# Graph attention on one core: 20, 16 and 20 dense tiles a layer, tile steps one slot later, scatters inside a later unit

**Profile.** How to read it: one execution, slowest core, us unless ns; L and a number is a source line. 1 busy time by engine, 2 the same in 40 slices (tenths; PEclk the granted TensorE clock), 3 DMA queues, 4 the chain that set the end, 5 groups by cost and what they waited for, 6 DMA issues and landing times. The chain is left out here.

```text
span 5708.6 us, 51241 instructions
## 1 busy us (share of the span) xinstructions
PE 2272.2 (40%) x11409; PEld 1534.9 (27%) x11605; DVE 3316.2 (58%) x8619; ACT 2165.2 (38%) x4543; POOL 3555.3 (62%) x3677
## 2 busy tenths in 40 slices
PE   3333332176676734556565366767640000000000
PEld 1111110055454522434444244545430000000000
DVE  5888887377777747878787476666641121122122
ACT  6666663055555524455455144545530000000000
POOL 0000001777777767777777677777777777777776
PEclk7666665588888865767676578878875555555555
DMA  8888883533333343333333433333323222222222
GB/s 342 330 330 328 328 326 123 133 77 79 77 78 78 76 98 72 72 72 74 74 72 73 96 76 78 78 77 78 78 68 57 59 58 59 60 60 60 60 61 55
DMA packets 292751, 646.01 MB, mean 113 GB/s; under 512 B 88818, under 2 KB 214518, under 8 KB 284319
## 3 DMA queue, kind: packets, MB, share of 16 engines
q0 software_dynamic: 120064, 261.12, 21.1%
q1 hardware_dynamic: 126368, 335.60, 16.6%
q10 hardware_dynamic: 46088, 46.68, 2.4%
HBM read 569.26 MB, written 73.85 MB: 113 GB/s over the span
## 5 line engine op out<-in xcount | busy, mean ns | idle before, releaser
L870 POOL DMA_INDIRECT region<-table,region x2217 | 2164.1, 976 | 684.2 <-issue 676.8
L918 POOL DMA_INDIRECT region<-table,region x1073 | 1022.0, 952 | 328.8 <-issue 326.6
L1246 PE MATMUL banks<-region,eq_or_turned 128*128 128x128 f32 x5632 | 959.0, 326 | 346.3 <-ACT eq_or_turned L1107 278.8
L1246 PEld LDWEIGHTS banks<-region,eq_or_turned 128*128 128x128 f32 x5632 | 846.6, 232 | 490.6 <-ACT eq_or_turned L1107 431.4
L1685 DVE TENSOR_REDUCE agg<-region 128x128 f32<-128x2176 f32 (+15 forms) x64 | 265.6, 4151 | 1153.1 <-DMA region<-table,region 1153.1
L843 POOL DMA_INDIRECT sorted_records<-region,rank_u x64 | 63.9, 998 | 990.4 <-DVE rank_u L1452 971.2
L1107 ACT ACTIVATE eq_or_turned<-banks 128x512 f32<-128x512 f32 x704 | 413.5, 593 | 519.6 <-PE banks L1234 516.6
L1535 DVE TENSOR_REDUCE agg<-region 128x128 f32<-128x2176 f32 (+10 forms) x148 | 564.5, 3814 | 0.9
L1147 ACT ACTIVATE region<-row 128x128 f32<-128x128 f32 x64 | 19.8, 309 | 1394.3 <-DMA row<-kept 1394.3
L1234 PE MATMUL banks<-ident,region 128*128 128x128 f32 x2816 | 514.0, 320 | 49.8 <-DVE region L1626 49.6
L1602 DVE CUSTOM_DVE_ANT_0 region<-banks,region 128x512 f32<-128x512 f32 x704 | 480.6, 683 | 65.6 <-ACT region L1078 60.8
(11 more groups left out here) (181 smaller groups left out, 3290.3 us busy)
## 6 DMA issues: line engine op xcount, KB each, us to landing
region<-adj SPq DMA_DIRECT2D x64, 4096.0 KB, 12.7
region<-table,region POOLq DMA_INDIRECT x3290, 2.6
kept<-new ACTq DMA_DIRECT2D x192, 130.0 KB, 2.4
row<-kept SPq DMA_DIRECT2D x192, 130.0 KB, 2.1
codes<-row ACTq DMA_DIRECT2D x64, 256.0 KB, 7.4
region<-table SPq DMA_DIRECT2D x3, 4224.0 KB, 20.8
row<-sorted_records SPq DMA_DIRECT2D x64, 129.0 KB
region<-kept SPq DMA_DIRECT2D x100, 65.0 KB
```

The lines of the kernel that those rows point to most:

```text
L870: nc.gpsimd.indirect_dma_start(gath[x_.g][:, k, :], None, table[x_.l], bass.IndirectOffsetOnAxis(idx_all[:, x_.n, k:k + 1], 0)).then_inc(g ...
L918: nc.gpsimd.indirect_dma_start(gath_last[n % 2][:, k, :], None, table[3], bass.IndirectOffsetOnAxis(idx_all[:, n, k:k + 1], 0)).then_inc(g ...
L1246: last = nc.tensor.matmul(acc_ps, w_eT[:, q % 2, j * P:(j + 1) * P], w_h[:, 4 * c + j, 0:F], start=(c == 0 and j == 0), stop=(c == QUADS - ...
```

**Old kernel.**

| what | value |
|---|---|
| time, median of 3 runs | 5707.68 us (5705.56 to 5711.87) |
| the profiled execution: its time, its span | 5710.32 us, 5708.6 us |
| busy, share of the span | GpSimd 62%, VectorE 58%, TensorE matmul 40%, ScalarE 38%, weight load 27% |
| last layer, 1073 gathers (L918) | 1022.0 us busy, 326.6 us between issues |
| scatters (L863), 192 | 1.005 us median, 56.1 us between issues |
| weighting a gathered tile (L1529), summing it (L1535), VectorE | 2.267 and 3.814 us mean |
| VectorE waits for gathered rows (L1490), three layers | 606.7 us, 115 times |
| GpSimd waits for another engine's last result of a layer (L863), three layers | at most 8.9 us at once |

**Computes.**

```python
h = relu(layernorm(x));  x = x + gat0(h)       # h@W, e = leaky(s_i + t_j), masked softmax, att @ h, elu
h = relu(layernorm(x));  x = x + gat1(h)       # the same, weights under 1e-4 set to 0, times the row's degree
h = relu(layernorm(x));  x = x + gat2(h)       # without W, without elu
h = relu(layernorm(x));  x = x + max over neighbours of h
```

**Change tried.** Four more tiles are dense in each of layers 0 to 2. Scores are made up to three chunks ahead (`banked`) instead of one or two slots ahead. Most steps of a tile are placed one to four slots later, in a new order inside the slot. GpSimd scatters the rows up to unit u - 3 after the first six gathers of unit u, where it scattered those up to u - 2 after all of them. `chunks_to` sums the chunks of the slots before k.

```diff
-    ND = (16, 12, 16)
+    ND = (20, 16, 20)
+    FIRST = 6
-    pace = [16 * (ND[l] + 0.85) / (last_unit_slot(l) - LATER[l] - 5) for l in range(3)]
+    pace = [16 * (ND[l] + 0.85) / (last_unit_slot(l) - LATER[l] - 4) for l in range(3)]
-        return k if k % SLOTS_A_UNIT in (4, 5, 0) else k + (4 - k) % SLOTS_A_UNIT
+        return k if k % SLOTS_A_UNIT in (5, 0, 1) else k + (5 - k) % SLOTS_A_UNIT
-    slots_of = [max(last_unit_slot(l) + 3, input_slot(l, ND[l] - 1) + 7) for l in range(3)]
+    slots_of = [max(last_unit_slot(l) + 7, input_slot(l, ND[l] - 1) + 10) for l in range(3)]
+    BANKS = 3
+    def banked(l, k):
+        last = CHUNKS * ND[l]
+        return range(min(last, chunks_to[l][k - 1] + BANKS) if k else 0, min(last, chunks_to[l][k] + BANKS))
...
 # GpSimd
-                        gather(Gathered(l, u))
+                        x_ = Gathered(l, u)
+                        gather(x_, range(min(FIRST, x_.cap)))
+                        upto = row_no[l]["gathered", u - 3] + 1 if u > 2 else 0
+                        for y_ in order[out_to:upto]:
+                            scatter(y_)
+                        out_to = max(out_to, upto)
+                        gather(x_, range(FIRST, x_.cap))
...
-                        upto = row_no[l]["gathered", u - 2] + 1 if u > 1 else 0
-                        for x_ in order[out_to:upto]:
-                            scatter(x_)
...
 # TensorE (ScalarE's steep the same way, over banked(l, k), first in its slot)
-                    hide_and_add(l, k + 2)
-                    for x_ in (row_at(l, k, 6), wide_at(l, k, 4)):
+                    hide_and_add(l, k)
+                    for x_ in (row_at(l, k, 10), wide_at(l, k, 7)):
                             row_multiply(x_)
-                    for x_ in (row_at(l, k, 5), wide_at(l, k, 3)):
+                    for x_ in (row_at(l, k, 9), wide_at(l, k, 6)):
                             row_transpose(x_)
...
 # ScalarE: probabilities 0 -> 1, row_exp 2/0 -> 4/1, rstd 3/1 -> 6/3, features 4/2 -> 8/5,
 #          turned 5/3 -> 9/6, product 6/4 -> 10/7, keep_row 8/6 -> 12/9 (row_at / wide_at); these now come
 #          before exponentials, signs and copies in the slot
...
 # VectorE
-                if wide_at(l, k, 0):
-                    wide_input(wide_at(l, k, 0))
                 if row_at(l, k, 0):
                     attention(row_at(l, k, 0))
                 score(l, k)
                 if l == 1:
                     threshold(l, k + 1)
...
+                if row_at(l, k, 5):
+                    residual(row_at(l, k, 5), agg[:], rsum[:])
+                done = wide_at(l, k, 0)
+                if done:
+                    wide_input(done)
+                done = wide_at(l, k, 0 if l == 2 else 2)
+                if done:
+                    residual(done, acc_ps, wide_factor(done))
...
-                for x_ in (row_at(l, k, 7), wide_at(l, k, 5)):
+                for x_ in (row_at(l, k, 11), wide_at(l, k, 8)):
                         mark(x_)
-                if row_at(l, k, 1):
-                    weigh(row_at(l, k, 1))
-                if row_at(l, k, 2):
-                    aggregate(row_at(l, k, 2))
-                for x_ in (row_at(l, k, 4), wide_at(l, k, 2)):
+                for x_ in (row_at(l, k, 7), wide_at(l, k, 4)):
                         normalise(x_)
+                if row_at(l, k, 2):
+                    weigh(row_at(l, k, 2))
+                if row_at(l, k, 3):
+                    aggregate(row_at(l, k, 3))
```

More of the change, by code:

```diff
@@ L129, in build @@
     inputs_in = [{input_slot(l, a): a for a in range(ND[l])} for l in range(3)]
-    slots_of = [max(last_unit_slot(l) + 3, input_slot(l, ND[l] - 1) + 7) for l in range(3)]
+    slots_of = [max(last_unit_slot(l) + 7, input_slot(l, ND[l] - 1) + 10) for l in range(3)]
+    chunks_to = [[sum(len(chunks_in[l].get(j, ())) for j in range(k)) for k in range(slots_of[l] + 2)] for l in range(3)]
+    BANKS = 3
+    def banked(l, k):
+        last = CHUNKS * ND[l]
+        return range(min(last, chunks_to[l][k - 1] + BANKS) if k else 0, min(last, chunks_to[l][k] + BANKS))
     rows_done = []
@@ L135, in build @@
         for k in range(slots_of[l]):
+            if k % SLOTS_A_UNIT == 5 and k < last_unit_slot(l):
+                rows.append(("gathered", k // SLOTS_A_UNIT))
             if k in inputs_in[l]:
                 rows.append(("wide", inputs_in[l][k]))
-            if k % SLOTS_A_UNIT == 2 and k < last_unit_slot(l):
-                rows.append(("gathered", k // SLOTS_A_UNIT))
         assert len(rows) == T
@@ L693, in mark_unattendable @@
             dve.wait_ge(row_done, rows_after(1, t))
+            at_least(dve, tflag_done, t)
             nc.vector.tensor_scalar(hzero[:], hsum[:, b:b + 1], 0.0, FAR, ALU.is_equal, ALU.mult).then_inc(hzero_done, 1)
@@ L783, in _ @@
                     for k in range(slots_of[l]):
-                        done = wide_at(l, k, 1)
+                        done = wide_at(l, k, 2)
                         if done and done.a + 1 < ND[l]:
@@ L787, in _ @@
                             load_row(Wide(l, done.a + 1), row_in)
-                        before = row_at(l, k, 2)
+                        before = row_at(l, k, 3)
                         if before and before.u + 3 < NS[l]:
@@ L791, in _ @@
                             load_own(Gathered(l, before.u + 3))
-                        before = row_at(l, k, 3)
+                        before = row_at(l, k, 5)
                         if before and before.u + 2 < NS[l]:
@@ L864, in scatter, with gather @@
                                                  new[:, b, F:XW], None).then_inc(tab_out[b], 16)
-                def gather(x_):
+                def gather(x_, slots):
                     at_least(pool, agg_done, x_.s - 2)
-                    for k in range(x_.cap):
+                    for k in slots:
                         nc.gpsimd.indirect_dma_start(
@@ L899, in _ @@
                                 gather_codes(Wide(l, a))
-                        upto = row_no[l]["gathered", u - 2] + 1 if u > 1 else 0
-                        for x_ in order[out_to:upto]:
-                            scatter(x_)
-                        out_to = max(out_to, upto)
                     for x_ in order[out_to:]:
@@ L1071, in steep @@
                 def steep(l, k):
-                    for a, c in chunks_in[l].get(k, ()):
-                        x_ = Wide(l, a)
+                    for n in banked(l, k):
+                        x_, c = Wide(l, n // CHUNKS), n % CHUNKS
                         n = CHUNKS * x_.d + c
@@ L1077, in steep @@
                         at_least(act, w_turned, QUADS * (x_.d - 2) + c + 1)
-                        nc.scalar.activation(scores[x_.o][:, c * GRP:(c + 1) * GRP], z_ps[n % 3], ACT.Relu,
+                        nc.scalar.activation(scores[x_.o][:, c * GRP:(c + 1) * GRP], z_ps[n % BANKS], ACT.Relu,
                                              scale=1.0 / SLOPE - 1.0).then_inc(relu_ready, 1)
@@ L1109, in slot @@
                 def slot(l, k):
-                    for x_ in (row_at(l, k, 8), wide_at(l, k, 6)):
+                    steep(l, k)
+                    if row_at(l, k, 1):
+                        probabilities(row_at(l, k, 1))
+                    for x_ in (row_at(l, k, 4), wide_at(l, k, 1)):
+                        if x_:
+                            row_exp(x_)
+                    for x_ in (row_at(l, k, 6), wide_at(l, k, 3)):
+                        if x_:
+                            node_act_rstd(act, x_.b, x_.m)
+                    for x_ in (row_at(l, k, 9), wide_at(l, k, 6)):
+                        if x_:
+                            row_turned(x_)
+                    for x_ in (row_at(l, k, 10), wide_at(l, k, 7)):
+                        if x_:
+                            row_product(x_)
+                    for x_ in (row_at(l, k, 8), wide_at(l, k, 5)):
+                        if x_:
+                            row_features(x_)
+                    for x_ in (row_at(l, k, 12), wide_at(l, k, 9)):
                         if x_:
                             keep_row(x_)
-                    steep(l, k + 1)
-                    if row_at(l, k, 0):
-                        probabilities(row_at(l, k, 0))
-                    for x_ in (row_at(l, k, 6), wide_at(l, k, 4)):
-                        if x_:
-                            row_product(x_)
-                    for x_ in (row_at(l, k, 5), wide_at(l, k, 3)):
-                        if x_:
-                            row_turned(x_)
                     exponentials(l, k)
@@ L1126, in slot @@
                     copies(l, k)
[L1127 to L1132, removed]
-                    for x_ in (row_at(l, k, 4), wide_at(l, k, 2)):
-                        if x_:
-                            row_features(x_)
                 for l in range(3):
@@ L1140, in _ @@
```

(32 more changed lines are left out.)

**Outcome.** Faster: a run takes 2.9% less time than it did.

The changed kernel takes 5541.6 us (median of 4 runs, 5538.6 to 5543.45) beside 5706.62 us before: a ratio of 0.9709, 95% interval 0.9692 to 0.9726. It is faster by 165 us, inside the range, but a third short of the 246 us forecast.

A forecast was written before the change was run, and what follows sets the result against it. The prediction took GpSimd's issue of gathers to bound the three attention layers: 5708 us less 274 saved, plus 10 for bubbles and 18 for drains, gave 5462 us; it predicted 5460 us, range 5425 to 5560.

The forecast's parts named there:

- GpSimd issues one gather after another at 1.281 us, and 226 fewer less 12 code gathers give 274 us.: Three attention layers: GpSimd's back-to-back gathers set the end; 226 fewer save 290 us, twelve code gathers return about 16 us.
- VectorE fits; bubbles cost 10 us.: Attention layers: VectorE rises to about 740 us in layer 0, 930 of 1001 us in layer 1; 10 us for bubbles.
- The later scatter was counted only in the drains.: Before the next layer's first gather, GpSimd waits for the last scatter: perhaps 6 us in each of three layers.
- The later steps remove small waits but lengthen the drains by 18 us.: Within layers small waits should go; between layers drains lengthen by 4 or 5 slots, 18 us in the sum.
- TensorE fits if the clock of 0.80 holds; else 0.66 and 5755 us.: Layer 0: TensorE takes 820 of 918 us at clock 0.80; at 0.66 it bounds, about 5755 us; chance slower 0.06.

**Why the prediction was right in direction and too high in size.**

The outcome, 165 us faster, is the fewer gathers less a new wait at GpSimd. GpSimd sets the end of the three attention layers, and 226 gathers fewer against 12 code gathers more took 274.9 us from its busy time and issue gaps. About 93 us of that came back as GpSimd standing at the code gather, the indirect DMA that brings a dense tile's packed adjacency rows and must wait until VectorE has unpacked the tile before last: 102.2 us in 20 waits, 9.5 us before. With the code gathers one unit later, nothing else changed, those waits disappeared and the kernel gained a further 74 us (0.9579 of the kernel before instead of 0.9709).

- *GpSimd issues one gather after another at 1.281 us, and 226 fewer less 12 code gathers give 274 us.* Right in sum: 274.9 us. That it fits to 1 us is luck. At the old means the busy time should have fallen by 209 us and fell by 198.6, as the mean gather rose from 976 to 981 ns; the gaps should have fallen by 65 us and fell by 76.3, as some of them are now part of a wait.
- *VectorE fits; bubbles cost 10 us.* This step failed in the bubbles: 93 us at the code gather instead of 10. The loads were about as forecast, counted from each layer's first gather: VectorE rose by 36 us to 762 of 969 us in layer 0 (39 forecast) and by 69 us to 939 of 1077 us in layer 1 (77 forecast). (The forecast's 701 and 853 us, and its stages of 918 and 1001 us, came from windows that began 72 and 53 us late; the 274 us saved do not depend on them.) Room was charged for where VectorE is busiest, in layer 1, yet the code waits were 22.0 us there and 52.7 us in layer 2, where it is busy 692 of 983 us. What was missing was the order of events. Room was counted as busy time against a stage, yet VectorE's slack, 606.7 us of waiting for gathered rows, had also hidden every wait in the other direction; after the change 88.4 us of it were left. The place of the code gather, `code_at`, which the diff does not touch, is rounded up to a whole unit and so stands 0 to 5 slots after the point that it is worked out from, two slots before the last chunk of the tile before last. In the changed kernel every code gather that waited over 0.3 us stood 0 to 3 slots after that point, and none of those at 4 or 5 did; with a dense tile every 12 slots in layers 0 and 2, eleven in a row stood that near. The near places were not new: 23 of 38 stood so before and 32 of 50 after. Before, VectorE was early enough for all but four of them.
- *The later scatter was counted only in the drains.* GpSimd's scatter of finished rows, now placed after six gathers of a later unit, also closes a ring. A dense tile has one `new` buffer, and its next result came 12 slots later, before the scatter had landed: VectorE waited 101 us in layer 2 and, as far as the trace tells, 41 us in layer 0 for scatters, so it was late for the code gather, and GpSimd waited for VectorE. With the scatters first in layer 2 alone, the code waits there fell from 52.7 to 14.4 us and the kernel gained 36 us. With the scatters first in every layer, layers 0 and 1 lost 24 and 26 us, since rows were then not finished (GpSimd's waits at the scatter rose from 18.3 to 50.4 us and from 14.9 to 39.7 us): there the six gathers of delay pay. In layer 1, where dense tiles come 13 to 18 slots apart, the code waits of 22 us are the timing of the code gather alone, as far as the trace tells; no run took the two apart there (with the scatters first in every layer they were 14.9 us).
- *The later steps remove small waits but lengthen the drains by 18 us.* The drains, GpSimd's waits for a layer's last rows, grew by 8 us. The other half was far too small: with 20, 16 and 20 dense tiles and the old steps, the kernel was only 0.9871 of the kernel before, so the new placing is worth 92 us here, and nothing at all with 16, 12 and 16 dense tiles (0.9999). With the old steps VectorE waited 173 us for ScalarE's `rstd`, with the new ones 23 us. The forecast took for granted that the denser slots would run at pace, and 92 of the 165 us hang on the new placing. That it is this wait which cost the time is read from the traces; no run took the parts of the placing apart.
- *TensorE fits if the clock of 0.80 holds; else 0.66 and 5755 us.* It fitted: TensorE was busy some 756 of 970 us in layer 0, where 820 of 918 were forecast. Its mean granted clock (a share of full speed, 2.4 GHz; the lower level is 1.2 GHz) rose from 0.80 to 0.85, 0.66 to 0.77 and 0.79 to 0.83 in layers 0, 1 and 2, while its busy share rose from 65 to 78%, 54 to 66% and 63 to 73%. With four more dense tiles alone the clock was 0.83, 0.76 and 0.84, with the new steps alone 0.80, 0.66 and 0.78: it came with the dense tiles. The Trainium skill, "TensorE: Matmul & The Clock Gate", section "What's actually happening", says that the clock is halved after idling and full when the array is kept busy; by that rule denser slots raise the clock, and the traces agree.

**What to carry to other kernels.**

When an engine that sets the pace is relieved, look at what waits in the other direction: each dependence that the old slack hid (here a buffer to be reused, and a result buffer not yet scattered) has to be placed anew against the new period. VectorE's busy shares of 70 to 87% in the three layers say that the work fits, not that it arrives in time. Before adding load, look up where each wait of the pacing engine is placed in slots, and how many slots are to spare, and not only how many microseconds it costs now: code gathers as near as before cost 9.5 us in four waits while VectorE ran early, and 102 us in twenty when it no longer did.

**What the runs showed of the hardware.**

In the changed kernel a scatter of 128 rows of 528 B landed 2.3 us after its start (median of 192, 3.5 us at most), and it was this landing, not the issue of 1.005 us, that held VectorE. The Trainium skill, "DMA: Bandwidth & Descriptors", section "Anatomy of one DMA — SWDGE (gpsimd) path", has a fixed cost of about 2.0 us and a small part by size; an estimate by that page is 2.15 us for these 67,584 bytes, near the measured 2.3 us.

The same indirect gather took 976 ns on GpSimd in the mean before, 981 ns after, 985 ns with the scatters first and 986 ns with the code gathers later. The last of these kernels is the fastest and the third is slower than the second, so the mean doesn't simply follow the pace. Of the 15.4 us that the later code gathers added to GpSimd's busy time, 3 us are in the last layer, where nothing was changed (a mean of 955 instead of 952 ns over 1073 gathers). No run isolates the reason.
